# Writing out the loops of every engine in a two-layer graph kernel

## The chip, the cores and the metric

The kernel runs on one core of a Trainium2 chip. The metric is the device time of one execution in microseconds. The engines of a core are TensorE (PE in the rows: matmuls, with PEld for the weight loads that overlap them), VectorE (DVE), ScalarE (ACT), GpSimd (POOL) and SyncE (SP), which here only starts transfers. Each engine runs a program of its own; they meet at semaphores.

## What is computed

`x` is 8192 x 256, `adj` is 8192 x 8192 (sparse in values, stored dense, 256 MB in float32), `weight` is 256 x 256. `_layernorm` has no scale or shift.

```python
def _L0_gnn_ref(x, support, weight):
    bw = jnp.sign(weight)
    ba = jnp.maximum(jnp.sign(x), 0.0)
    xw = ba @ bw.T
    return jax.nn.relu(support @ xw)

def _L1_gnn_ref(cur, incidence_m):
    mask = incidence_m > 0
    head = mask.astype(incidence_m.dtype)
    head = head / jnp.maximum(jnp.sqrt(jnp.sum(head * head, axis=-1, keepdims=True)), 1e-12)
    inc = incidence_m + head
    return (inc @ cur) / jnp.sum(inc, axis=-1, keepdims=True)

h = jnp.maximum(_layernorm(x, axis=-1), 0.0)
x = x + _L0_gnn_ref(h, adj, L0_gnn_weight)
h = jnp.maximum(_layernorm(x, axis=-1), 0.0)
x = x + _L1_gnn_ref(h, adj)
```

## The kernel before

The 8192 rows are cut into G = 16 groups of 512 (four tiles of 128). For a group, the 8192 columns of `adj` are walked in NB = 32 batches of 256 (JB = 2 blocks of 128), and a batch arrives as one transposed block of 128 x 1024 float32, 512 KB. SyncE loads these blocks into the ring `adj_ring` of 8 slots, once over for layer 1 and once more for layer 2: 1024 loads. A load waits until the block that held its slot has been used up.

There are three stages.

- **Products** (lines 584 to 617): for each group `means` (4-byte matmuls against `averaging`, line 587), `make_binary` on VectorE (409), `products` (597), and a copy into `feats` by ScalarE (243).
- **Layer 1** (`group1` on each engine): for each batch ScalarE rounds the block into `hi_ring` (line 250), VectorE makes the mask (425) and the remainder into `lo_ring` (428), and TensorE multiplies `batch1`: 8 matmuls of 258 columns with hi (628), in every second batch 16 narrow ones for the masks (634), and 8 with lo (640). The rings hi and lo are PARTS = 4 deep. Beside the batches runs the chain that finishes the group before: sums (440, 443), layernorm statistics, roots, `h`. A group waits at its start for its accumulator bank, which was released by the sums of the group before the last.
- **Layer 2** (`group2`): VectorE makes `inc` from `adj` (530, 539), ScalarE rounds it to hi (346), GpSimd takes the remainder (232), and TensorE multiplies `batch2`: 8 matmuls of 512 columns with hi (677) and 4 with lo (683). The group before is turned back (692) and finished (546) beside it.

Every engine's program is written out for the first groups and in part for the last, and has hardware loops (`Fori`) between them. The body of a loop is two groups in the layers (the banks and buffers alternate), four in the products stage, one in SyncE's program, and four batches in GpSimd's. In a body each wait that depends on the group counts against a register, and addresses into `feats`, `x` and `out` are computed in registers.

| engine | loops (line), times round |
|---|---|
| TensorE | products (609) 2, layer 1 (659) 7, layer 2 (708) 7 |
| VectorE | products (416) 3, layer 1 (519) 7, layer 2 (575) 7 |
| ScalarE | products (240) 8, layer 1 (329) 6, layer 2 (391) 6 |
| SyncE | products (191) 3, layer 1 (200) 15, layer 2 (211) 15 |
| GpSimd | layer 2 (229) 128 |

On TensorE the loop of layer 1 begins with group 2, that of layer 2 with group 1.

Of the kernel before, what the change touches and what calls it, by code (L numbers as in the profile page):

```python
# [31 lines left out]
PARTS = 4  # L32
INCS = 2
XTS = 4
# [4 lines left out]
def two_layers(nc, x, x_t, adj_p, w_t, out):  # L39
# [3 lines left out]
    G = N // GW  # L43
    NB = J // JB
    K1 = G * NB
# [16 lines left out]
    with ExitStack() as ctx:  # L62
# [86 lines left out]
        def mean_bank(q):  # L149
            return ps[:, q, :]  # L150

        def xw_banks(q):
            return ps[:, 2 + 2 * q:4 + 2 * q, :]
# [21 lines left out]
        @block.sync  # L175
        def _(sp):
            sp.dma_start(w_raw, wt_v).then_inc(w_in, 16)

            def load_adj(g, b):
                sp.dma_start(adj[:, b % SLOTS, :], adj_p[bass.ds((g * NB + b) * P, P), :]  # L180
                             ).then_inc(adj_in[b % SLOTS], 16)

            def load_xt(c, q):
                sp.dma_start(xt_buf[q].rearrange("p (k e) -> p k e", k=KD),
                             xt_v[:, :, bass.ds(c * GW, GW)]).then_inc(xt_in[q], 16)

            for q in range(XTS):
                load_xt(q, q)
            for b in range(PARTS):
                load_adj(0, b)  # L190
            with sp.Fori(1, G // XTS) as i:
                for q in range(XTS):
                    sp.wait_ge(binary_ready, XTS * (i - 1) + q + 1)
                    load_xt(XTS * i + q, q)
            for b in range(PARTS, SLOTS):
                load_adj(0, b)
            for b in range(SLOTS, NB):
                sp.wait_ge(lo_ready, b - SLOTS + 1)
                load_adj(0, b)
            with sp.Fori(1, G) as g:  # L200
                for b in range(NB):
                    sp.wait_ge(lo_ready, g * NB + b - SLOTS + 1)
                    load_adj(g, b)

            for b in range(NB):
                if b < SLOTS:
                    sp.wait_ge(lo_ready, K1 + b - SLOTS + 1)
                else:
                    sp.wait_ge(inc_ready, JB * (b - SLOTS + 1))
                load_adj(0, b)  # L210
            with sp.Fori(1, G) as g:
                for b in range(NB):
                    sp.wait_ge(inc_ready, JB * (g * NB + b - SLOTS + 1))
                    load_adj(g, b)

        @block.gpsimd
        def _(pool):
            nc.gpsimd.memset(avg[:], 1.0 / D).then_inc(consts, 1)  # L218
            nc.gpsimd.memset(ones[:], 1.0).then_inc(consts, 1)
            nc.gpsimd.memset(feats[:, :, 2 * D:ROW].bitcast(F32), 1.0).then_inc(consts, 1)  # L220
            nc.gpsimd.memset(deg[:], 0.0).then_inc(parts_free, PARTS)
            nc.gpsimd.memset(deg2[:], 0.0).then_inc(acc_free, 2)
            nc.gpsimd.memset(ncol[:], 0.0).then_inc(consts, 1)  # L223
            nc.gpsimd.memset(eye[:], 1.0).then_inc(eye_ones, 1)  # L224
            pool.wait_ge(eye_ones, 1)
            nc.gpsimd.affine_select(eye[:], eye[:], [[-1, P]], ALU.is_equal, 0.0, base=0,  # L226
                                    channel_multiplier=1).then_inc(consts, 1)

            with pool.Fori(0, K1 // PARTS) as n:  # L229
                for s in range(PARTS):  # L230
                    pool.wait_ge(hi_ready, K1 + PARTS * n + s + 1)  # L231
                    nc.gpsimd.tensor_tensor(lo[:, s, :], inc[:, s % INCS, :], hi[:, s, :].bitcast(F32),  # L232
                                            ALU.subtract).then_inc(lo_ready, 1)

        @block.scalar
        def _(act):
            act.wait_ge(w_in, 16)
            nc.scalar.activation(sgn_w[:], w_raw, ACT.Sign).then_inc(sign_ready, 1)

            with act.Fori(0, G // 2) as i:  # L240
                for q in range(2):
                    act.wait_ge(xw_ready, 2 * i + q + 1)
                    nc.scalar.activation(feats[:, bass.ds((2 * i + q) * TILES, TILES), D:2 * D],  # L243
                                         xw_banks(q).rearrange("p b (t d) -> p (b t) d", d=D),
                                         ACT.Copy).then_inc(xw_stored, 1)
# [45 lines left out]
            def group1(g, q, chain=True, first_chain=False, last=False):  # L291
                c, cq = g - 1, 1 - q
                for b in range(NB):
                    split1(g, b)
                    if chain:
                        if b == 13:
                            take_roots(c)
                        if b in (18, 20, 22, 24):
                            take_h(c, cq, (b - 18) // 2)
                        if b == 23:  # L300
                            store_norms(c, cq, first=first_chain)
                        if b == 26:
                            h_high(c, cq)
                        if b == 30:
                            store_h_lo(c)
                    if last and b % 4 == 3 and b > 4:
                        load_h_lo(b // 4 - 1)
                if chain and not last:
                    act.wait_ge(x1_stored, 16 * g)
                    load_x(g + 1, cq)  # L310
# [15 lines left out]
            load_x(1, 1)  # L326
            group1(0, 0, chain=False)
            group1(1, 1, first_chain=True)
            with act.Fori(1, G // 2 - 1) as i:
                for q in range(2):  # L330
                    group1(2 * i + q, q)
            group1(G - 2, 0)
# [55 lines left out]

            group2(0, 0, first=True)
            group2(1, 1, second=True)  # L390
            with act.Fori(1, G // 2 - 1) as i:
                for q in range(2):
                    group2(2 * i + q, q)
            group2(G - 2, 0, norms=1)
# [7 lines left out]
        def _(dve):  # L402

            def make_binary(c, rounds, q):
                dve.wait_ge(xt_in[q], 16 * rounds)
                dve.wait_ge(mean_ready, c + 1)
                if not isinstance(c, int) or c >= 2:
                    dve.wait_ge(xw_ready, c - 1)
                nc.vector.tensor_tensor(binary[:, q % 2, :, :],  # L409
                                        xt_buf[q].rearrange("p (k e) -> p k e", k=KD),  # L410
                                        mean_bank(q % 2)[:, None, :].broadcast_to([P, KD, GW]),
                                        ALU.is_gt).then_inc(binary_ready, 1)

            for q in range(XTS):
                make_binary(q, 1, q)
            with dve.Fori(1, G // XTS) as i:
                for q in range(XTS):
                    make_binary(XTS * i + q, i + 1, q)
            dve.wait_ge(binary_ready, G)
# [96 lines left out]

            group1(0, 0, chain=False)
            group1(1, 1, first_chain=True)
            with dve.Fori(1, G // 2) as i:
                for q in range(2):  # L520
                    group1(2 * i + q, q)

# [49 lines left out]
            group2(0, 0, first=True)  # L572
            dve.wait_ge(stats, G * STEPS)
            group2(1, 1)
            with dve.Fori(1, G // 2) as i:
                for q in range(2):
                    group2(2 * i + q, q)
            finish2(G - 1, 1)
# [2 lines left out]
        def _(pe):  # L581
            mm = nc.tensor.matmul

            def means(rounds, q):
                pe.wait_ge(xt_in[q], 16 * rounds)
                for k in range(KD):
                    ins = mm(mean_bank(q % 2), avg[:], xt_buf[q][:, k * GW:(k + 1) * GW],  # L587
                             start=k == 0, stop=k == KD - 1)
                ins.then_inc(mean_ready, 1)

            def products(c, q):
                pe.wait_ge(binary_ready, c + 1)
                if not isinstance(c, int) or c >= 2:
                    pe.wait_ge(xw_stored, c - 1)
                for t in range(TILES):
                    for k in range(KD):
                        ins = mm(xw_banks(q % 2)[:, t // 2, (t % 2) * D:(t % 2 + 1) * D],  # L597
                                 binary[:, q % 2, k, t * P:(t + 1) * P], sgn_w[:, k, :],
                                 start=k == 0, stop=k == KD - 1)
                ins.then_inc(xw_ready, 1)  # L600
# [5 lines left out]
            for q in range(XTS):  # L606
                products(q, q)
                means(1 + (q + 2) // XTS, (q + 2) % XTS)
            with pe.Fori(1, G // XTS - 1) as i:
                for q in range(XTS):  # L610
                    products(XTS * i + q, q)
                    means(i + 1 + (q + 2) // XTS, (q + 2) % XTS)
# [43 lines left out]

            group1(0, 0, chain=False, reuse=False)
            group1(1, 1, reuse=False)
            with pe.Fori(1, G // 2) as i:
                for q in range(2):  # L660
                    group1(2 * i + q, q)

# [42 lines left out]
            pe.wait_ge(acc_free, 2 + G)  # L705
            group2(0, 0, first=True)
            pe.wait_ge(norm_taken, G)
            with pe.Fori(0, G // 2 - 1) as i:
                group2(2 * i + 1, 1)
                group2(2 * i + 2, 0)  # L710
            group2(G - 1, 1)
# [22 lines left out]
```

## Time and profile before

| | us |
|---|---|
| median of 3 runs | 2679.02 (2677.35 to 2680.66) |
| profiled execution, own time | 2677.25 |
| its span, first to last instruction | 2675.3 |

| engine | busy us | share of the span | instructions |
|---|---|---|---|
| TensorE matmuls | 2617.6 | 98% | 18768 |
| TensorE weight loads | 2306.5 | 86% | 18768 |
| VectorE | 2319.3 | 87% | 3520 |
| ScalarE | 1179.5 | 44% | 1187 |
| GpSimd | 1234.0 | 46% | 524 |

The products stage ends at about 56 us, layer 1 at about 1213 us, layer 2 at the end. Register and branch instructions are not counted as busy; time in which an engine waited for nothing that the profile knows is called "issue". TensorE's clock is shown as a share of its full 2.4 GHz: 1.00 or, at the lower level of 1.2 GHz, 0.5; a window's figure is the mean.

### The profile page before, as it was taken

How to read it: one execution, taken by the hardware profiler on the slowest of the kernel's cores; microseconds unless marked ns; L12 is line 12 of the kernel's file. 1: busy time of each engine (PE TensorE's matmuls, PEld its weight loads, DVE VectorE, ACT ScalarE, POOL GpSimd, SP SyncE). 2: the span in 40 equal slices, each digit the busy share in tenths (PEclk: the TensorE clock that was granted, in tenths of full speed). 3: DMA queues.
4: the chain of work that ended last, by engine and by line, in shares of the span. 5: the costliest groups of instructions: out<-in, count | busy, mean ns of one | idle time of the engine just before them, and what ended most of it. 6: DMA issues, size and time to landing. Idle time of an engine off the chain costs nothing.

```text
span 2675.3 us, 53550 instructions
## 1 busy us (share of the span) xinstructions
PE 2617.6 (98%) x18768; PEld 2306.5 (86%) x18768; DVE 2319.3 (87%) x3520; ACT 1179.5 (44%) x1187; POOL 1234.0 (46%) x524
## 2 busy tenths in 40 slices
PE   8999999999999999998999999999999999999999
PEld 5999999999999999996888788888887887888887
DVE  4888988898888788889988889888898898889886
ACT  3455545454545454553433334343343333433333
POOL 0000000000000000006988888888888888888886
PEclk9999999999999999999999999999999999999999
DMA  7788878787878788796666656665666666665652
GB/s 241 248 264 266 263 238 267 232 267 249 268 239 267 244 264 265 230 336 227 213 212 196 204 192 212 199 204 189 208 207 200 199 199 203 200 204 196 205 195 97
DMA packets 204266, 602.46 MB, mean 225 GB/s; under 512 B 18368, under 2 KB 66816, under 8 KB 204032
## 3 DMA queue, kind: packets, MB, share of 16 engines
q1 hardware_dynamic: 152080, 545.59, 62.1%
q10 hardware_dynamic: 51952, 53.52, 6.1%
q8 instruction: 176, 2.88, 0.4%
q14 instruction: 58, 0.48, 0.1%
HBM read 574.36 MB, written 24.67 MB: 224 GB/s over the span
## 4 chain that ended last, share of the span: by engine, by line
PE 53%; issue 46%; POOL 1%; DVE 0%; ACT 0%; POOLq 0%; DVEq 0%
PE ps L677 35%; PE ps L683 17%; POOL lo_ring L232 1%; PE ps L692 1%; DVE x_group L546 0%; ACT h_group L352 0%; DVEq L62 0%; POOLq L231 0%; POOLq L229 0%; POOL averaging L218 0%; POOL feats L220 0%; POOL norm_columns L223 0%; PE ps L646 0%; POOL identity L224 0%; POOL identity L226 0%
## 5 line engine op out<-in xcount | busy, mean ns | idle before, releaser
L232 POOL TENSOR_TENSOR lo_ring<-inc_ring,hi_ring 128x1024 fp32r<-128x1024 f32 x512 | 1232.8, 2410 | 1425.8 <-ACT hi_ring L346 1424.4
L677 PE MATMUL ps<-hi_ring,feats 128*128 128x512 f32 x4096 | 1040.4, 396 | 10.6 <-ACT hi_ring L346 5.0
L677 PEld LDWEIGHTS ps<-hi_ring,feats 128*128 128x128 f32 x4096 | 769.8, 188 | 196.5 <-issue 10.0
L346 ACT ACTIVATE hi_ring<-inc_ring 128x1024 fp32r<-128x1024 f32 x512 | 543.5, 1062 | 881.2 <-PE ps L683 567.2
L250 ACT ACTIVATE hi_ring<-adj_ring 128x1024 fp32r<-128x1024 f32 x512 | 542.5, 1061 | 544.9 <-PE ps L640 524.5
L539 DVE TENSOR_TENSOR inc_ring<-adj_ring,ps 128x512 f32<-128x512 f32 x1024 | 657.4, 683 | 104.6 <-POOL lo_ring L232 103.1
L530 DVE SCALAR_TENSOR_TENSOR ps<-adj_ring,ps 128x512 f32<-128x512 f32 x1024 | 659.1, 689 | 17.9 <-issue 15.4
L428 DVE TENSOR_TENSOR lo_ring<-adj_ring,hi_ring 128x1024 fp32r<-128x1024 f32 x512 | 624.1, 1219 | 11.4 <-ACT hi_ring L250 11.4
L628 PE MATMUL ps<-feats,hi_ring 128*128 128x258 f32 x4096 | 582.9, 285 | 33.1 <-DVE sums L443 14.8
L640 PE MATMUL ps<-feats,lo_ring 128*128 128x258 f32 x4096 | 601.1, 289 | 0.0
L628 PEld LDWEIGHTS ps<-feats,hi_ring 128*128 128x128 f32 x4096 | 533.5, 192 | 34.7 <-issue 33.6
L683 PE MATMUL ps<-lo_ring,feats 128*128 128x512 f32 x2048 | 558.1, 394 | 0.7 <-POOL lo_ring L232 0.7
L640 PEld LDWEIGHTS ps<-feats,lo_ring 128*128 128x128 f32 x4096 | 529.3, 191 | 0.2 <-DVE lo_ring L428 0.2
L425 DVE TENSOR_SCALAR inc_ring<-adj_ring 128x1024 bf16<-128x1024 f32 x512 | 353.1, 690 | 146.4 <-PE ps L640 142.8
L683 PEld LDWEIGHTS ps<-lo_ring,feats 128*128 128x128 f32 x2048 | 385.0, 188 | 90.4 <-POOL lo_ring L232 1.5
L634 PE MATMUL ps<-ones,inc_ring 128*128 128x2 bf16 x4096 | 141.6, 164 | 0.0
L634 PEld LDWEIGHTS ps<-ones,inc_ring 128*128 128x128 bf16 x4096 | 119.3, 96 | 11.6
L546 DVE SCALAR_TENSOR_TENSOR x_group<-ps,inv_degree,x_group 128x256 f32<-128x256 f32 x64 | 26.6, 478 | 36.5 <-PE ps L692 36.5
L258 ACT ACTIVATE h_group<-x_group,ln_shift,inv_root 128x256 f32<-128x256 f32 x64 | 37.5, 586 | 0.0
L243 ACT ACTIVATE feats<-ps 128x1024 f32 x16 | 16.4, 1025 | 31.0 <-PE ps L597 31.0
L409 DVE TENSOR_TENSOR h_group<-inc_ring,ps 128x1024 bf16<-128x1024 f32 x8 | 9.8, 1221 | 19.0 <-PE ps L587 19.0
L448 DVE BATCH_NORM_STATS2 bn_parts<-x_group 128x6 f32<-128x256 f32 x64 | 23.9, 415 | 0.0
(48 smaller groups left out, 264.8 us busy)
## 6 DMA issues: line engine op xcount, KB each, us to landing
adj_ring<-adj_packed SPq DMA_DIRECT2D x1024, 512.0 KB, 4.3
x_group<-x ACTq DMA_DIRECT2D x16, 512.0 KB, 8.6
x_scratch<-x_group ACTq DMA_DIRECT2D x16, 512.0 KB, 6.4
x_group<-x_scratch ACTq DMA_DIRECT2D x16, 512.0 KB, 5.0
out<-x_group ACTq DMA_DIRECT2D x16, 512.0 KB, 5.4
hlo_scratch<-h_lo ACTq DMA_DIRECT2D x15, 512.0 KB, 5.7
feats<-hlo_scratch ACTq DMA_DIRECT2D x7, 1024.0 KB, 8.4
inc_ring<-x_t SPq DMA_DIRECT2D x8, 512.0 KB, 3.9
```

The costliest lines, as they stand in the source:

```text
L232: nc.gpsimd.tensor_tensor(lo[:, s, :], inc[:, s % INCS, :], hi[:, s, :].bitcast(F32), ALU.subtract).then_inc(lo_ready, 1)
L250: nc.scalar.activation(hi[:, b % PARTS, :], adj[:, b % SLOTS, :], ACT.Copy).then_inc(hi_ready, 1)
L346: nc.scalar.activation(hi[:, b % PARTS, :], inc[:, b % INCS, :], ACT.Copy).then_inc(hi_ready, 1)
L425: nc.vector.tensor_scalar(masks[:, b % PARTS, :], adj[:, b % SLOTS, :], 0.0, None, ALU.is_gt).then_inc(mask_ready, 1)
L428: nc.vector.tensor_tensor(lo[:, b % PARTS, :], adj[:, b % SLOTS, :], hi[:, b % PARTS, :].bitcast(F32), ALU.subtract).then_inc(lo_ready, 1)
L530: nc.vector.scalar_tensor_tensor(out=u_ps[:, j, :], in0=adj[:, b % SLOTS, tiles[j]], scalar=0.0, in1=norm_ps(q), op0=ALU.is_gt, op1=ALU.mu ...
L539: nc.vector.tensor_tensor(inc[:, b % INCS, tiles[j]], adj[:, b % SLOTS, tiles[j]], u_ps[:, j, :], ALU.add).then_inc(inc_ready, 1)
L628: mm(acc1(q, t, 0, D + 2), hi[:, b % PARTS, at:at + P], feats[:, JB * b + j, D:ROW], start=b == 0 and j == 0, stop=False, skip_group_check ...
L634: mm(acc1(q, t % TILES, D + 2, D + 4), masks[:, s % PARTS, t * P:(t + 1) * P], ones[:], start=False, stop=False, skip_group_check=True)
L640: ins = mm(acc1(q, t, 0, D + 2), lo[:, b % PARTS, at:at + P], feats[:, JB * b + j, D:ROW], start=False, stop=False, skip_group_check=True)
L677: mm(acc2_t(q, f), feats[:, JB * b + j, at:at + P], hi[:, b % PARTS, j * GW:(j + 1) * GW], start=b == 0 and j == 0 and part == 0, stop=Fal ...
L683: ins = mm(acc2_t(q, f), feats[:, JB * b + j, f * P:(f + 1) * P], lo[:, b % PARTS, j * GW:(j + 1) * GW], start=False, stop=False, skip_gro ...
```

## The change

Each `Fori` becomes a Python `for` over the same numbers, so that the program of each engine holds every group of both layers one after another, and each register in an address or a wait becomes a constant. Nothing else is edited; the two conditions on `isinstance(c, int)` are simplified, since `c` is now always a number.

```diff
@@ sync
-            with sp.Fori(1, G // XTS) as i:
+            for i in range(1, G // XTS):
                 for q in range(XTS):
                     sp.wait_ge(binary_ready, XTS * (i - 1) + q + 1)
                     load_xt(XTS * i + q, q)
...
-            with sp.Fori(1, G) as g:
+            for g in range(1, G):
                 for b in range(NB):
                     sp.wait_ge(lo_ready, g * NB + b - SLOTS + 1)
                     load_adj(g, b)
...
-            with sp.Fori(1, G) as g:
+            for g in range(1, G):
                 for b in range(NB):
                     sp.wait_ge(inc_ready, JB * (g * NB + b - SLOTS + 1))
                     load_adj(g, b)
@@ gpsimd
-            with pool.Fori(0, K1 // PARTS) as n:
+            for n in range(0, K1 // PARTS):
@@ scalar
-            with act.Fori(0, G // 2) as i:
+            for i in range(0, G // 2):
...
-            with act.Fori(1, G // 2 - 1) as i:
+            for i in range(1, G // 2 - 1):
                 for q in range(2):
                     group1(2 * i + q, q)
...
-            with act.Fori(1, G // 2 - 1) as i:
+            for i in range(1, G // 2 - 1):
                 for q in range(2):
                     group2(2 * i + q, q)
@@ vector
-                if not isinstance(c, int) or c >= 2:
+                if c >= 2:
                     dve.wait_ge(xw_ready, c - 1)
...
-            with dve.Fori(1, G // XTS) as i:
+            for i in range(1, G // XTS):
...
-            with dve.Fori(1, G // 2) as i:
+            for i in range(1, G // 2):
                 for q in range(2):
                     group1(2 * i + q, q)
...
-            with dve.Fori(1, G // 2) as i:
+            for i in range(1, G // 2):
                 for q in range(2):
                     group2(2 * i + q, q)
@@ tensor
-                if not isinstance(c, int) or c >= 2:
+                if c >= 2:
                     pe.wait_ge(xw_stored, c - 1)
...
-            with pe.Fori(1, G // XTS - 1) as i:
+            for i in range(1, G // XTS - 1):
...
-            with pe.Fori(1, G // 2) as i:
+            for i in range(1, G // 2):
                 for q in range(2):
                     group1(2 * i + q, q)
...
-            with pe.Fori(0, G // 2 - 1) as i:
+            for i in range(0, G // 2 - 1):
                 group2(2 * i + 1, 1)
                 group2(2 * i + 2, 0)
```

The first place is TensorE at the end of the body of its loop in layer 1 (the last two batches, then the jump back or, the last time, on into layer 2). Before:

```order
L628 MATMUL ps<-feats,hi_ring 128x258 x8
L640 MATMUL ps<-feats,lo_ring 128x258 x8
L624 REGISTER_ALU
L628 MATMUL ps<-feats,hi_ring 128x258 x8
L634 MATMUL ps<-ones,inc_ring 128x2 x16
L640 MATMUL ps<-feats,lo_ring 128x258 x8
L659 REGISTER_ALU
L659 COMPARE_AND_BRANCH
```

After, the same place on TensorE between groups 3 and 4, the second half being the first batches of group 4:

```order
L628 MATMUL ps<-feats,hi_ring 128x258 x8
L634 MATMUL ps<-ones,inc_ring 128x2 x16
L640 MATMUL ps<-feats,lo_ring 128x258 x8
L628 MATMUL ps<-feats,hi_ring 128x258 x8
L640 MATMUL ps<-feats,lo_ring 128x258 x8
L628 MATMUL ps<-feats,hi_ring 128x258 x8
L634 MATMUL ps<-ones,inc_ring 128x2 x16
L640 MATMUL ps<-feats,lo_ring 128x258 x8
```

No matmul has moved; the register instruction of each batch and the pair at the jump are gone.

The second place is VectorE at the end of the body of its loop in layer 2. Before:

```order
L538 ISA
L539 TENSOR_TENSOR inc_ring<-adj_ring,ps 128x512
L538 REGISTER_ALU
L539 TENSOR_TENSOR inc_ring<-adj_ring,ps 128x512
L575 REGISTER_ALU
L575 COMPARE_AND_BRANCH
```

After, VectorE in the midst of layer 2:

```order
L530 SCALAR_TENSOR_TENSOR ps<-adj_ring,ps 128x512 x2
L539 TENSOR_TENSOR inc_ring<-adj_ring,ps 128x512 x2
L530 SCALAR_TENSOR_TENSOR ps<-adj_ring,ps 128x512 x2
L539 TENSOR_TENSOR inc_ring<-adj_ring,ps 128x512 x2
L530 SCALAR_TENSOR_TENSOR ps<-adj_ring,ps 128x512 x2
```

Here too only register instructions and the jump are gone, and pairs of line 539 now follow each other directly. SyncE's and GpSimd's programs become one row each: 1020 loads of blocks behind the products stage, and 512 subtractions.

## Rows read from the trace of the kernel before

**Rows 1.** The page: busy us (share of the span) x instructions, by engine.
```profile
PE 2617.6 (98%) x18768; PEld 2306.5 (86%) x18768; DVE 2319.3 (87%) x3520; ACT 1179.5 (44%) x1187; POOL 1234.0 (46%) x524
```

**Rows 2.** Waits: engine, line, waited for; us in total, times, longest us.
```profile
PEld ps L628 <- issue: 33.6, 7, 6.2
...
DVE ps L530 <- issue: 15.4, 6, 2.7
PE ps L628 <- DVE sums L443: 14.8, 3, 5.0
...
PEld ps L597 <- issue: 8.5, 29, 0.6
```

**Rows 3.** Timeline, layer 1: start, us, engine, line, operation [idle us before].
```profile
339.48 1.79 PEld L628 LDWEIGHTS ps<-feats,hi_ring 128*128 128x128 f32 x8 [3.94 <-issue]
484.90 1.79 PEld L628 LDWEIGHTS ps<-feats,hi_ring 128*128 128x128 f32 x8 [5.01 <-issue]
1067.09 1.79 PEld L628 LDWEIGHTS ps<-feats,hi_ring 128*128 128x128 f32 x8 [5.21 <-issue]
...
339.49 2.08 PE L628 MATMUL ps<-feats,hi_ring 128*128 128x258 f32 x8 [3.74 <-issue]
341.37 1.77 PE L640 MATMUL ps<-feats,lo_ring 128*128 128x258 f32 x8
...
196.71 1.11 PE L628 MATMUL ps<-feats,hi_ring 128*128 128x258 f32 x8
```

**Rows 4.** Windows, line 628 (last: all engines): length, busy, PEclk, DMA share, GB/s.
```profile
56.60:127.26 70.66, 36.69 (x257) 0.98 0.78 249
127.26:196.71 69.45, 35.86 (x257) 1.00 0.80 259
196.71:266.15 69.44, 35.86 (x257) 1.00 0.81 268
266.15:339.49 73.34, 35.86 (x257) 1.00 0.82 269
339.49:410.49 71.00, 36.81 (x256) 0.98 0.76 246
...
992.47:1067.09 74.62, 35.86 (x256) 1.00 0.82 266
1067.09:1139.19 72.10, 37.62 (x256) 0.96 0.71 235
1139.19:1213.06 73.87, 35.96 (x256) 1.00 0.96 342
...
56.60:1139.19 1082.59, 1056.37 (x11534) 1044.35 (x11535) 934.24 (x1285) 557.58 (x581) 0.00 (x0) 0.98 0.78 255
```

**Rows 5.** The same windows in layer 2, line 677: groups 1, 9 and 14.
```profile
1312.49:1402.52 90.03, 64.74 (x256) 1.00 0.64 207
...
2035.02:2126.12 91.10, 65.03 (x257) 1.00 0.61 195
...
2487.73:2577.78 90.05, 64.76 (x257) 1.00 0.60 205
```

**Rows 6.** Timeline of layer 2 where VectorE's loop jumps back.
```profile
1574.84 1.29 DVE L530 SCALAR_TENSOR_TENSOR ps<-adj_ring,ps 128x512 f32<-128x512 f32 x2 [2.63 <-issue]
...
1575.39 2.02 PE L677 MATMUL ps<-hi_ring,feats 128*128 128x512 f32 x8
...
1578.57 4.80 POOL L232 TENSOR_TENSOR lo_ring<-inc_ring,hi_ring 128x1024 fp32r<-128x1024 f32 x2 [2.21 <-ACT hi_ring L346]
```

**Rows 7.** DMA queues of kind instruction: packets, MB, share of 16 engines.
```profile
q8 instruction: 176, 2.88, 0.4%
q14 instruction: 58, 0.48, 0.1%
```

**Rows 8.** Groups by line: busy us, mean ns, idle before (GpSimd 1312:2577, ScalarE 60:1139).
```profile
L232 POOL TENSOR_TENSOR lo_ring<-inc_ring,hi_ring 128x1024 fp32r<-128x1024 f32 x450 | 1082.7, 2409 | 186.5 <-ACT hi_ring L346 186.1
...
L250 ACT ACTIVATE hi_ring<-adj_ring 128x1024 fp32r<-128x1024 f32 x479 | 508.5, 1062 | 510.2 <-PE ps L640 501.5 <-ACT norm_turned L272 8.7
```

## The prediction

> **What bounds the kernel now.** The first view is the table of busy time: TensorE works 2617.6 us of a span of 2675.3 us, and the next engine, VectorE, 2319.3 us [rows 1]. So the time is TensorE's work plus 57.7 us in which it does none, and an edit that changes no arithmetic can only act on those 57.7 us, or on the clock at which the work runs. The second view is the list of waits, for TensorE alone. Its weight loads (which run ahead of the matmuls, so their idle time is the cleanest) stood 33.6 us in 7 pieces at line 628 "for issue", that is for nothing another engine or a transfer owed them; the longest, 6.2 us, is the start of layer 1 [rows 2]. The other six are 33.6 - 6.2 = 27.4 us. The third view, the timeline of TensorE, tells where they lie: 339.48, 484.90 and on to 1067.09 us, always some 145 us apart, which is two groups of 512 rows [rows 3]. The body of the loop at line 659 is two groups, it runs seven times, and it jumps back six times: six pieces, six jumps.
>
> The fourth view cuts layer 1 into its groups, each window from the first hi matmul of a group to that of the next [rows 4]. Groups 1 and 2 take 69.45 and 69.44 us. Group 1 is written out already, group 2 is the first in the loop, entered without a jump back: loop instructions and waits on registers cost nothing there, and line 628 goes on at 196.71 us with no idle time noted before it [rows 3]. Group 3, which ends at the first jump back, takes 73.34 us; group 4, which follows the jump, 71.00 us, though nothing in it waits. Its first 16 matmuls took 2.08 + 1.77 us where 8 take 1.11 us in the steady state [rows 3], and the granted clock of that window is 0.98 against 1.00 [rows 4]: after an idle time of 3.9 us TensorE restarts at the lower of its two clocks (1.2 instead of 2.4 GHz). The jump is paid twice, in idle time and in slow matmuls.
>
> **The change part by part.** The arithmetic, the waits' meanings, the order of every engine and all buffers stay; the pieces of order shown above differ by branches and register instructions alone. What goes is 13 jumps back on TensorE (one in the products stage, six in each layer) and those of the other engines.
>
> *Layer 1, TensorE.* From the first hi matmul at 56.60 us to group 15 at 1139.19 us lie 15 groups in 1082.59 us. With no jump back I give group 0 its 70.66 us and the 14 others 69.45 us: 1042.96 us. Gain 39.6 us. By parts: 27.1 us are the excess of the groups that end in a jump (73.34 - 69.45 = 3.9 for the first, up to 74.6 - 69.45 = 5.2), which agrees with 27.4 us from the list of waits, and 12.5 us are the slow restart (71.00 - 69.45 = 1.55 us in the first case, 72.10 - 69.45 = 2.65 us in the last, at a clock of 0.96) [rows 4]. All of it is on the path, since TensorE has nothing else to do in it. Group 15 (73.87 us) leaves the loop without a jump back and holds the loads of h's low parts and the passage to layer 2; I leave it as it is.
>
> *Layer 2, TensorE.* Groups 1 to 14 run from 1312.49 to 2577.78 us: 1265.29 us. Group 1, ahead of any jump, takes 90.03 us, and group 14, behind the last, 90.05 us; the longest one behind a jump takes 91.10 us [rows 5]. 14 x 90.03 = 1260.4 us: gain 4.9 us. It is an eighth of layer 1's because TensorE's matmuls here have 512 columns instead of 258 and what is queued lasts longer while the sequencer is away; the clock stays at 1.00. Group 0 (it holds the last normalisation) and group 15 were never in a loop of TensorE.
>
> *Products stage.* One jump back on TensorE in a body of 40 matmuls; its matmuls' weight loads waited for issue 29 times, 0.6 us at most [rows 2]. I cost it at nothing; the bounds are 0 and 0.6 us.
>
> *VectorE, ScalarE, GpSimd, SyncE.* VectorE's jumps back in layer 2 are seen: 2.63 us idle for issue at 1574.84 us. They are covered: GpSimd resumes 2.21 us late at 1578.57 us, but TensorE's next matmuls start at 1575.39 us with no idle time [rows 6], because the rings of hi and lo are four batches deep. Removing them gives nothing. What these engines get in exchange is a longer program. Two queues fetch code: 176 packets, 2.88 MB in all, and 58 packets, 0.48 MB [rows 7], so code is already streamed, 16.4 KB and 8.3 KB at a time. TensorE's body is far larger than such a block, so most of its stream is straight code now, and groups 1 and 2 show that crossing a block costs it nothing. ScalarE, GpSimd and SyncE are different: their loops may stay resident now and will be fetched throughout. What one crossing may cost them I bound by 0 and by VectorE's 2.63 us for a jump, the nearest row. In front of that stands cover: ScalarE idles 501.5 us of layer 1 waiting for TensorE (1.05 us a batch), GpSimd 186.5 us of 1265 in layer 2 (0.41 us a batch) [rows 8], each up to four batches ahead of its reader, and SyncE loads eight slots ahead. A single 2.63 us is hidden in all three. I take 0 and keep 5 us for the range.
>
> The sum: 39.6 + 4.9 = **44.5 us** off the profiled execution's 2677.25 us (span 2675.3 us), 2632.8 us. The median of the runs is 1.8 us above that execution, so the forecast for the median is 2679.0 - 44.5 = 2634.5, say **2634 us**, 1.7% less.
>
> **A rule weighed.** The trace has 3.9 to 5.2 us of idle weight loading at each jump back of layer 1 [rows 3]. The Trainium skill, "Advanced Engine Details and Errata", section Control Flow Timing, gives a compare-and-branch about 108 ns; an estimate from that page for 13 jumps is 1.4 us, which would leave 2678 us. That is the border rival in full, below, with its 2%. The Trainium skill, "Runtime: NRT & Kernel Launch", section Instruction fetch mechanics, say that a taken branch whose target is outside the fetched window must wait for its code, and the rows side with that. No run here yet shows that the idle time is a fetch.
>
> **The rivals.**
> *The stall belongs to the border between groups, not to the jump.* The list of waits gives three of the six pieces to "DVE sums L443", 14.8 us [rows 2], the release of the accumulator bank. If those were real, 15.4 us of idle time and some 6.8 us of slow restart would stay: gain 22 us, 2657 us. If all six were, nothing would be gained and the time would be 2679 us. Against it: the bank was released a whole group earlier (a group waits for the sums of the group before the last), and the borders inside the loop body (group 4 to 5 at 410.49 us) have no idle time. 3% for the first, 2% for the second.
>
> *Layer 1 runs into the supply of adjacency blocks, and the kernel gets slower.* The pauses let SyncE's queue refill the ring of eight slots. Layer 1 drew 255 GB/s on average; a steady 69.45 us a group needs 265, the mean of groups 1 to 3 [rows 4]. The point of decision: if no more than 255 GB/s could be sustained, the groups would take 1082.59 / 15 = 72.2 us, as now, and the gain of layer 1 would be gone; at 245 GB/s they take 75.1 us, 15 x 2.9 = 44 us more than now, 2718 us with layer 2's gain. Against it: groups 1 to 3 moved 259, 268 and 269 GB/s in a row without one wait for a block, and group 15 moved 342 GB/s. 3%.
>
> *Fetching shows on the engines that were resident.* A crossing costs 2.63 us and some meet a moment without cover, say six of the crossings of ScalarE, GpSimd and SyncE (as built their programs come to 255 KB, 31 blocks of 8.3 KB): 16 us, with restarts at the lower clock at worst 20, so 2650 to 2654 us. For it: nothing in this trace shows ScalarE streaming. Against it: the cover above, and VectorE, which streams its code in layer 2, waited for issue just six times, once for each jump [rows 2]. 6%.
>
> **How the numbers follow.** 86% for the forecast, whose own range is 2629 (all bounds in favour, and the products stage) to 2640 us (5 us of uncovered fetches). That alone would hold 8 in 10; since the third rival starts where it ends, half of that rival's price is taken in as well: 2628 to 2648 us. Within 0.2% of 2679 us (5.4 us, about what a measurement can tell) is the border rival in full: 2%. Slower by more is the supply rival: 3%. Faster: 95%.
>
> **What would show it.** In the profile after, weight loads at line 628 should wait for issue once (about 6 us, at the start of layer 1); group k of layer 1 should start 69.45 us after group k-1 throughout; layer 2's first matmul should come at about 1173 us instead of 1213.06; the granted clock of layer 1 should be 1.00 in every group from 1 to 14; VectorE's 2.6 us gaps in layer 2 should be gone with no effect; packets of the first code queue should fall from 176, since nothing is fetched twice. Idle time at 145 us steps would refute the jump as cause; waits for adjacency blocks, the supply; waits for hi at line 628, the streaming of ScalarE.

## The result and the profile after

| | before | after |
|---|---|---|
| median us | 2678.18 (2675.71 to 2680.66, 4 runs) | 2637.09 (2635.34 to 2640.67, 4 runs) |
| profiled execution, its span us | 2677.25, 2675.3 | 2635.34, 2633.6 |
| ratio of the times | | 0.9848, 95% interval 0.9831 to 0.9865 |

The written-out program is 1.5% faster: 41.1 us by the medians, 41.7 us by the two spans. Forecast were 44.5 us and 2634 us. Wherever a ratio stands below with two numbers behind it, these are its 95% interval.

The page of the changed kernel: busy time by engine, and the two queues that fetch code (packets, MB, share), which answer to [rows 1] and [rows 7].

```profile
PE 2604.3 (99%) x18768; PEld 2296.7 (87%) x18768; DVE 2321.3 (88%) x3520; ACT 1180.6 (45%) x1187; POOL 1235.0 (47%) x524
...
q8 instruction: 147, 2.41, 0.4%
q14 instruction: 71, 0.58, 0.1%
```

TensorE runs the same 18768 matmuls and stands for 29 us instead of 58. Its busy time fell by 13 us too, with no matmul removed; that is about the 12.5 us that the groups behind the jumps had lost at the lower clock. The first queue moved 147 packets instead of 176, the second 71 instead of 58.

The list of waits of the changed kernel, the lines that answer to [rows 2]:

```profile
PEld ps L628 <- issue: 5.9, 1, 5.9
```

One piece at line 628 is left, the start of layer 1; the six others are gone, and with them all waits of line 628 for "DVE sums L443" and VectorE's six waits for issue at line 530. The windows by group of layer 1 (line 628) in the changed kernel, against [rows 4]: groups 0, 1, 3, 4, 5, 14 and 15.

```profile
56.20:127.80 71.60, 37.35 (x256) 0.96 0.76 247
127.80:197.25 69.45, 35.86 (x256) 1.00 0.80 260
266.69:336.13 69.44, 35.86 (x256) 1.00 0.82 266
336.13:405.58 69.45, 35.86 (x257) 1.00 0.82 263
405.58:475.02 69.44, 35.86 (x257) 1.00 0.82 272
1030.56:1099.99 69.43, 35.85 (x256) 1.00 0.83 263
1099.99:1175.25 75.26, 35.96 (x256) 0.99 0.96 343
```

Every group from 1 to 14 takes what groups 1 and 2 took before, at the full clock. The most useful view for all that follows cuts TensorE's program into four stretches: groups 0 to 14 of layer 1, group 15 with the passage, group 0 of layer 2, and groups 1 to 14 of layer 2. In the kernel before, first profile (columns: length, TensorE busy, PEclk, DMA share, GB/s; the second row was among the rows above and is 73.87 us):

```profile
56.60:1139.19 1082.59, 1056.37 (x11534) 0.98 0.78 255
...
1213.06:1312.49 99.43, 93.71 (x386) 0.97 0.63 211
1312.49:2577.78 1265.29, 1262.57 (x5490) 1.00 0.62 201
```

and in the changed kernel:

```profile
56.20:1099.99 1043.79, 1043.79 (x11534) 1.00 0.82 264
1099.99:1175.25 75.26, 70.13 (x771) 0.99 0.96 343
1175.25:1275.50 100.25, 94.75 (x386) 0.96 0.63 209
1275.50:2536.11 1260.61, 1260.61 (x5489) 1.00 0.62 201
```

In the first and last of them TensorE is now busy from end to end: there is nothing left that a loop could have cost. 38.8 us went from layer 1, 4.7 us from layer 2, and the two stretches between are 2.2 us longer.

### The profile page after: what moved, and what is told of

It reads as the page before. It is cut to its first block, busy times and chain, and to the rows that moved or that the text cites. A ratio compares the mean times of both kernels' runs of the same rounds, so it can differ in the third digit from the quotient of the medians.

```text
span 2633.6 us, 46727 instructions
## 1 busy us (share of the span) xinstructions
PE 2604.3 (99%) x18768; PEld 2296.7 (87%) x18768; DVE 2321.3 (88%) x3520; ACT 1180.6 (45%) x1187; POOL 1235.0 (47%) x524
## 4 chain that ended last, share of the span: by engine, by line
PE 97%; DVE 2%; issue 1%; DMA 1%; ACT 0%; ACTq 0%; DVEq 0%; SPq 0%
PE ps L677 35%; PE ps L640 19%; PE ps L628 18%; PE ps L683 18%; PE ps L634 4%; PE ps L587 1%; PE ps L692 1%; PE ps L597 1%; DVE inc_ring L539 0%; DVE ps L530 0%; DMA hlo_scratch<-h_lo 0%; DMA inc_ring<-x_t 0%; DMA x_group<-x 0%; DVE lo_ring L428 0%; DVE degree L487 0%
## 5 line engine op out<-in xcount | busy, mean ns | idle before, releaser
L628 PE MATMUL ps<-feats,hi_ring 128*128 128x258 f32 x4096 | 575.3, 283 | 6.7 <-ACT hi_ring L250 6.7
L628 PEld LDWEIGHTS ps<-feats,hi_ring 128*128 128x128 f32 x4096 | 527.1, 189 | 7.2 <-issue 5.9
L546 DVE SCALAR_TENSOR_TENSOR x_group<-ps,inv_degree,x_group 128x256 f32<-128x256 f32 x64 | 26.5, 477 | 36.9 <-PE ps L692 36.9
L243 ACT ACTIVATE feats<-ps 128x1024 fp32r<-128x1024 f32 x16 | 16.4, 1026 | 31.1 <-PE ps L597 31.1
```

The costliest lines, as they stand in the source:

```text
L628: mm(acc1(q, t, 0, D + 2), hi[:, b % PARTS, at:at + P], feats[:, JB * b + j, D:ROW], start=b == 0 and j == 0, stop=False, skip_group_check ...
```

## The experiments

Twelve kernels. "Excess" is the length of a stretch over that of the changed kernel (1043.79 us in layer 1, 1260.61 us in layer 2). The theory: a jump back on TensorE costs because its target must be fetched again. The first rivals: other engines' loops or register waits hold it up; the border between groups; any jump. A jump back over a whole body of the kernel before is called far, one over a few instructions near. A "block" of code is one packet of the first code queue, 16384 bytes: the changed kernel's trace has 37605 instructions on TensorE and 147 such packets, which makes 256 instructions a block.

### Which engine

`e1_tensor_only` is the kernel before with TensorE's three loops written out, and `e2_others_only` the changed kernel with TensorE's three loops put back:

```diff
 e1, @block.tensor alone
-            with pe.Fori(1, G // XTS - 1) as i:
+            for i in range(1, G // XTS - 1):
...
-            with pe.Fori(1, G // 2) as i:
+            for i in range(1, G // 2):
...
-            with pe.Fori(0, G // 2 - 1) as i:
+            for i in range(0, G // 2 - 1):
```

> Only TensorE's program is written out; the loops of VectorE, ScalarE, GpSimd and SyncE stay. Theory (the cost is TensorE's own jumps back): all of the gain, 41 us off the kernel before, with VectorE's 2.6 us gaps of layer 2 still there and covered. Rival (the other engines' jumps or waits on registers hold TensorE up at the same borders): clearly less, 10 to 30 us, and idle time left on TensorE at 145 us steps.

> TensorE keeps its three loops, all other engines are written out. Theory: within 3 us of the kernel before, and the six idle pieces of 3.9 to 5.2 us at line 628 stay. Rival (others hold TensorE up): 10 to 30 us faster. Rival (fetching shows on engines that were resident): some us slower than before.

`e1_tensor_only`: 2636.66 us, ratio to before 0.9852 (0.9834 to 0.9869), the same as the changed kernel. `e2_others_only`: 2675.17 us, ratio 0.9993 (0.9983 to 1.0002): no difference that was measured. The stretches of e1, and of e2 (layer 1, layer 2):

```profile
56.25:1099.74 1043.49, 1043.49 (x11534) 1.00 0.81 264
...
1275.08:2535.69 1260.61, 1260.61 (x5489) 1.00 0.62 202
```

```profile
56.15:1138.69 1082.54, 1056.74 (x11534) 0.98 0.79 255
...
1316.47:2578.29 1261.82, 1261.46 (x5490) 1.00 0.62 202
```

VectorE's gap at its jump is still there in e1, in the list of waits, and costs nothing:

```profile
DVE ps L530 <- issue: 14.6, 6, 2.7
```

So the whole gain is TensorE's. Six VectorE gaps of up to 2.7 us alone leave layer 2 at 1260.61 us to the hundredth. And code streamed throughout on VectorE, ScalarE, GpSimd and SyncE (71 packets of the second queue in e2) delays nothing that was measured.

### Which layer

`e3_layer1_loop_back` and `e4_layer2_loop_back` are the changed kernel with one loop of TensorE put back each:

```diff
 e3, @block.tensor
-            for i in range(1, G // 2):
+            with pe.Fori(1, G // 2) as i:
 e4, @block.tensor
-            for i in range(0, G // 2 - 1):
+            with pe.Fori(0, G // 2 - 1) as i:
```

> The changed kernel with TensorE's loop of layer 1 put back, nothing else. Theory: 39 to 40 us slower than the changed kernel (six pieces of idle time, 27 us, and six slow restarts, 12 us), layer 2 as in the changed kernel. If the size of the terms is wrong, the groups of layer 1 show by how much.

> The changed kernel with TensorE's loop of layer 2 put back, nothing else. Theory: 4 to 5 us slower than the changed kernel. If VectorE's jumps back had a part in the 4.9 us that the sum gave to layer 2, then less, 1 to 3 us, since VectorE is written out here.

e3: 2677.47 us, ratio to before 1.000 (0.9991 to 1.001): 40.4 us slower than the changed kernel. e4: 2634.52 us, ratio 0.9843 (0.9826 to 0.9859), not slower at all, where 4 to 5 us were expected. The two stretches with the loops, first e3's layer 1, then e4's layer 2, and e4's first code queue:

```profile
56.85:1141.98 1085.13, 1056.56 (x11535) 0.98 0.78 254
```

```profile
q8 instruction: 110, 1.80, 0.3%
```

```profile
1277.96:2538.57 1260.61, 1260.61 (x5489) 1.00 0.61 201
```

In e4 TensorE jumps back six times over 1636 instructions at no cost. The packets tell why: 110 against 147 are 37 fewer, about six rounds of a body of 6.4 blocks. The body was fetched once and kept. The kernel before has the same body and fetched it each time (176 packets). What differs is what stands ahead of it, and so where it begins; e9 and e10, below, test that.

### The border, or the jump

`e5_loop_shifted` puts the border of TensorE's loop in layer 1 into the middle of a group, `e6_four_group_body` makes the body twice as long:

```diff
 e5, @block.tensor
-            for i in range(1, G // 2):
-                for q in range(2):
-                    group1(2 * i + q, q)
+            first, second = range(NB // 2), range(NB // 2, NB)
+            group1(2, 0, part=first)
+            with pe.Fori(1, G // 2 - 1) as i:
+                group1(2 * i, 0, part=second)
+                group1(2 * i + 1, 1)
+                group1(2 * i + 2, 0, part=first)
+            group1(G - 2, 0, part=second)
+            group1(G - 1, 1)
 e6, @block.tensor
+            for q in range(2):
+                group1(2 + q, q)
+            with pe.Fori(1, G // 4) as i:
+                for q in range(4):
+                    group1(4 * i + q, q % 2)
```

> The changed kernel with a loop on TensorE in layer 1 whose border lies in the middle of a group: body = second half of group 2i, group 2i+1, first half of group 2i+2, six times round, five jumps back. If the jump makes the stall: five pieces of idle time of 3.5 to 5.2 us, each 35 us after the start of groups 4, 6, 8, 10 and 12, none at their starts, and about 33 us more than the changed kernel. If the border between groups made it (bank release, sums): no idle time in mid-group.

> The changed kernel with a loop of four groups per body on TensorE in layer 1, three times round from group 4: two jumps back instead of six. A cost per jump: two stalls, at the starts of groups 8 and 12, 13 us more than the changed kernel. A cost that goes with groups walked in a loop (registers, waits): 12 groups of it, nearly all of 39 us.

e5: 2665.14 us (ratio 0.9959, 0.9944 to 0.9974). TensorE in the timeline of e5, at the start of group 4 and in its middle (start, us, engine, line, operation, idle us before):

```profile
336.08 1.11 PE L628 MATMUL ps<-feats,hi_ring 128*128 128x258 f32 x8
337.03 1.14 PE L640 MATMUL ps<-feats,lo_ring 128*128 128x258 f32 x8
...
374.08 1.44 PE L628 MATMUL ps<-feats,hi_ring 128*128 128x258 f32 x8 [3.18 <-issue]
```

The stall moved with the jump, 38 us into the group, and left the border clean. Its excess in layer 1 is 1070.25 - 1043.79 = 26.5 us for five jumps, 5.3 us each, less than the 33 us expected; idle pieces were 3.0 to 3.5 us. e6: 2648.09 us (0.9891, 0.9848 to 0.9934), layer 1:

```profile
55.45:1114.18 1058.73, 1049.84 (x11534) 0.99 0.80 260
```

14.9 us of excess for two jumps (13 us were expected), though 12 groups still run in a loop. The cost goes by the jump, and groups in a loop are free. Over e3, e5 and e6 a far jump costs 5.3 to 7.5 us of layer 1, idle time and slow restart together.

### A jump without a fetch

`e7_near_jumps_8` and `e8_near_jumps_40` add tiny loops to the changed kernel, where the kernel before has its far jumps:

```diff
             def group1(g, q, chain=True, reuse=True):
+                if g >= 4 and g % 2 == 0:
+                    with pe.Fori(0, 8):        (40 in e8)
+                        pe.wait_ge(acc_free, g + 1)
                 pe.wait_ge(acc_free, g + 1)
```

> The changed kernel with a tiny loop, one register instruction and a jump, 8 times round, at the starts of groups 4, 6, 8, 10, 12 and 14 of layer 1 on TensorE: 7 jumps back each, over three instructions. If a jump costs by itself what it costs in the kernel before, 7 x 3.9 = 27 us per place, 160 us in all. If what costs is fetching the code at a far target: 7 jumps of 0.1 to 0.2 us, about 1 us per place, most of it behind matmuls already queued: 0 to 6 us in all and little idle time.

> The same tiny loops, 40 times round: 39 near jumps per place. Fetch theory: 4 to 8 us of pause per place without any code to fetch, so idle time of 3 to 7 us, and behind it the same slow restart at the lower clock (1.5 to 2.7 us) as behind a far jump: the restart belongs to the idle time and not to the jump. If the restart belonged to the far jump, the first matmuls behind these pauses would run at full speed.

e7: 2650.13 us (ratio to before 0.9898, 0.9856 to 0.9941). e8: 2733.74 us (1.0211, 1.0165 to 1.0256). At the start of group 4 in e7, then in e8 (the name "ACT hi_ring" in the first is only the semaphore that the waiting matmul carries; ScalarE had written that buffer before 336 us, and the tiny loop ended at 338.4 us):

```profile
335.76 1.19 PE L640 MATMUL ps<-feats,lo_ring 128*128 128x258 f32 x8
338.60 1.77 PE L628 MATMUL ps<-feats,hi_ring 128*128 128x258 f32 x8 [1.64 <-ACT hi_ring L250]
```

```profile
334.56 1.19 PE L640 MATMUL ps<-feats,lo_ring 128*128 128x258 f32 x8
349.16 2.06 PE L628 MATMUL ps<-feats,hi_ring 128*128 128x258 f32 x8 [13.41 <-issue]
```

32 more rounds made the pause 13.41 - 1.64 = 11.8 us longer: 0.37 us for a round of a wait, a register instruction and a jump. That is two to four times what I expected, and e7's 15.9 us of excess (1059.72 us in layer 1) is a miss against 0 to 6. But a round costs an eighth or less of a far jump's idle time (3.0 to 5.2 us), so the jump itself is not what costs. Seven rounds are 2.6 us and left 1.6 us of idle time: as an estimate, about 0.9 us is covered by matmuls already queued. The group behind such a pause, first in e8, then in two places of e7, one at the lower and one at the full clock:

```profile
349.16:420.37 71.21, 36.93 (x257) 0.97 0.70 230
```

```profile
338.60:409.59 70.99, 70.99 (x770) 0.98 0.78 250
480.79:550.31 69.52, 69.52 (x770) 1.00 0.79 260
```

No code was fetched again here, and the restart at 1.2 GHz is there all the same: 1.4 to 2.7 us behind each of e8's six pauses of 13.4 us, and 1.5 us behind three of e7's six pauses of 1.6 us, the three others going on at full clock. The restart belongs to the idle time.

### Where the body begins

`e9_before_moved_64` is the kernel before, `e10_layer2_loop_moved_192` is e4, each with idle instructions on TensorE between the layers (two such waits make one instruction):

```diff
+            for _ in range(128):        (384 in e10)
+                pe.wait_ge(consts, 5)
             pe.wait_ge(acc_free, 2 + G)
             group2(0, 0, first=True)
```

> The kernel before with all its loops, and 64 idle instructions on TensorE between the layers, so that the body of its layer 2 loop (6.4 blocks of code) begins a quarter of a block later. Theory: a jump costs only where the body doesn't fit what TensorE holds; this body spans 7 or 8 blocks depending on where it begins, and e4_layer2_loop_back (no cost, 110 packets of code) had 7. Then this shift makes it stay: packets of the first code queue fall from 176 to about 140, groups 1 to 14 of layer 2 take 90.03 to 90.05 us each although VectorE still jumps back, and the time falls by 3 to 5 us. Rival (where the body lies has no part): 176 packets and 4 to 5 us of excess in layer 2 as before.

> e4_layer2_loop_back with 192 idle instructions on TensorE ahead of layer 2, which moves the same loop body by three quarters of a block. Theory: it now spans 8 blocks and is fetched again in each round: packets rise from 110 to about 150, and layer 2 shows 0.5 to 2 us of excess on TensorE's jumps back (as in e2_others_only, 1.1 us). Rival: 110 packets and no excess, as before the shift.

e9: 2673.21 us, ratio 0.9989 (0.9976 to 1.0002), so the time alone does not show it, but the trace does. Code queue and layer 2 of e9, then both of e10:

```profile
q8 instruction: 122, 2.00, 0.3%
```

```profile
1310.71:2571.32 1260.61, 1260.61 (x5490) 1.00 0.62 201
```

```profile
q8 instruction: 165, 2.70, 0.4%
```

```profile
1283.64:2546.48 1262.84, 1261.84 (x5489) 1.00 0.63 202
```

Both went as forecast in kind. With 64 more instructions ahead of it the body stays (122 packets) and layer 2 has no excess, with VectorE's jumps still in place. With 192 the body that stayed in e4 is fetched in each round (165 packets) and 2.2 us of excess are back, where 0.5 to 2 us were expected. The packets were misjudged both times, 140 and 150: six rounds of a body of 6.4 blocks are 38, but 54 packets went from the kernel before to e9 and 55 came from e4 to e10. So each far jump of this loop draws nine packets, two to three more than the body it runs. (e10's 192 instructions also made a pause of 19.8 us between the layers, which is why its time, 2645.47 us, says nothing of layer 2.) By the built programs the body, 6.39 blocks of 256 instructions, begins 0.44 of a block into one in the kernel before, 0.69 in e9, 0.60 in e4 and 0.35 in e10: it stays at 0.60 and 0.69 and not at 0.35 and 0.44. One unknown offset of 0.40 to 0.56 blocks makes it span 7 blocks in the first pair and 8 in the second. (Counted in the traces instead, the body begins at 0.48, 0.73, 0.71 and 0.46; the pairs are the same and the offset would be 0.29 to 0.52.) That reading, 7 fit and 8 don't, explains all four; the offset itself was not measured. Layer 1's body has 3146 instructions, 12.3 blocks, and was fetched again in every run that had it.

The traces also hold the jumps themselves, by the line of the `Fori` on TensorE's sequencer: how often the compare-and-branch ran, and its shortest, median and longest duration in ns. The shortest is the last round of a loop, in which it isn't taken. The kernel before in layer 1 and in layer 2, then layer 2 of e9, e4 and e10, then the tiny loops of e7:

```profile
L659 PEldq COMPARE_BRANCH  x7: 76/5179/5987, 334.4 to 1208.9; - x7
L708 PEldq COMPARE_BRANCH  x7: 76/4058/4659, 1488.5 to 2573.7; - x7
...
L710 PEldq COMPARE_BRANCH  x7: 76/208/223, 1486.7 to 2567.3; - x7
L708 PEldq COMPARE_BRANCH  x7: 76/208/240, 1454.0 to 2534.5; - x7
L710 PEldq COMPARE_BRANCH  x7: 76/3927/4522, 1459.7 to 2542.4; - x7
...
L650 PEldq COMPARE_BRANCH  x48: 76/208/237, 335.7 to 1046.6; - x48
```

A branch that isn't taken is 0.08 us, one back into held code 0.21 us, and the twelve far ones of the two layers before are 3.9 to 6.0 us each. In each of those twelve a packet of the first code queue moves (336.78 us, for 0.97 us, within the branch from 334.42 to 339.13 us), and in e4 and e9 none moves at the six jumps of layer 2. That is the fetch seen directly, and the wait stands in the first profile already. The packet takes about 1 us of the 4 to 6; what fills the rest is open.

`e11_small_body` turns this to use, in layer 1:

```diff
+                loop = range(4, 20) if g > 1 else ()
                 for b in range(NB):
-                    batch1(g, b, q)
+                    if b not in loop:
+                        batch1(g, b, q)
+                    elif b == loop[0]:
+                        with pe.Fori(1, 5) as n:
+                            for s in range(PARTS):
+                                batch1(g, s, q, base=PARTS * n)
```

> The changed kernel, but batches 4 to 19 of groups 2 to 15 of layer 1 run on TensorE in a loop of four batches (some 206 instructions, under one block), four times round: 42 jumps back where the kernel before has 6. Theory (a jump back into code that is still held costs 0.37 us of TensorE's sequencer, and queued matmuls cover that): groups stay at 69.4 to 69.8 us, the time within 5 us of the changed kernel, the clock at 1.00, packets of code about 117. Rival (each jump costs what is seen at far ones): 42 x 6 us, about 250 us more. Between them: 42 x 0.37 us, 16 us, if nothing covers it.

2636.54 us, ratio to before 0.984 (0.9823 to 0.9858), the changed kernel's time. Its code queue and layer 1:

```profile
q8 instruction: 116, 1.90, 0.3%
```

```profile
55.77:1099.72 1043.95, 1043.95 (x11535) 1.00 0.83 264
```

42 jumps back, waits on registers and addresses in registers, and not one pause: TensorE is busy for all of 1043.95 us. Single jumps of 0.37 us are covered by queued matmuls. Six far jumps cost 39 to 42 us in the same stretch. No tried version beats the changed kernel; e1 and e11 equal it with shorter programs.

### The kernel before once more

> The kernel before once more, for a second profile. Two questions. The forecast was 2.8 us too large, by three stretches that no loop of TensorE touches: group 0 of layer 1 (70.66 us before, 71.60 after), group 15 (73.87, 75.26) and group 0 of layer 2 (99.43, 100.25). If they vary by execution, this profile differs from the first by 1 us or more in at least one of them; if the change lengthens them, they repeat within 0.3 us. And layer 2: if jumps of VectorE and TensorE together make its excess of 4.7 us, it repeats above 3.5 us, where e2_others_only (TensorE's alone) had 1.2 us and e10_layer2_loop_moved_192 2.2 us.

Its four stretches (execution 2679.42 us, span 2677.5 us):

```profile
56.38:1141.98 1085.60, 1058.15 (x11535) 0.98 0.76 254
1141.98:1217.51 75.53, 71.37 (x771) 0.98 0.94 330
1217.51:1317.71 100.20, 92.70 (x386) 0.98 0.63 216
1317.71:2579.97 1262.26, 1261.70 (x5489) 1.00 0.60 202
```

Against the first profile, group 15 is 1.7 us longer, group 0 of layer 2 0.8 us, and group 0 of layer 1 1.2 us (71.81 us, from 56.38 to 128.19 us). That answers the first question: all three vary between executions of the same kernel, by about as much as the change seemed to lengthen them. Layer 2's excess is 1.7 us here, not 4.7, which was to repeat above 3.5 us if jumps of VectorE and TensorE together made it: that idea falls.

## Why the prediction held, and where it was off

**What bounds, and where the idle time lies.** Right. Idle time at 145 us steps was TensorE's own: e1 takes all of it away, e2 none, and e5 moves it by moving the jump. The name "DVE sums L443" in three of six cases was, as argued, only the semaphore that a waiting instruction happened to carry; those waits went with the jumps. The prediction said that no run yet showed the idle time to be a fetch; the branch's own duration of up to 6.0 us in the first trace was the row for it, and was not read.

**Layer 1, 39.6 us.** Right in mechanism and size. Idle time 27.1 us and restarts 12.5 us added to what the windows lost. The profile after gave 38.8 us, e3 gives 41.3 us for putting the loop back, the second profile of before 41.8 us.

**Layer 2, 4.9 us.** The term matched the pair of profiles (4.7 us), but that is luck: it was sized from the same execution that it was then compared with, and the excess varies, 1.2 us in e2, 1.7 us in e12, 2.2 us in e10, 4.7 us in the first profile. The reason given, that what is queued lasts longer, the first trace bears out: behind the start of the far branch TensorE still works 1.3 us in layer 1 and 4.2 us in layer 2, and the branch takes 4.4 to 6.0 us in the one and 3.9 to 4.7 us in the other. So in layer 2 the queue covers nearly all of it, and the little that is left hangs on each branch; in the first profile nearly all of the 4.7 us is lost within 10 us of the ends of the six branches. What I had not seen is that this loop's cost hangs on where its body begins, and that e4 and e9 have none at all.

**Products stage, 0.** Its one jump back took 0.25 us in the first trace, and the change brought forward the start of layer 1 by 0.4 us (56.60 to 56.20 us), no more than it varies: 56.38 us in e12, 55.5 to 56.9 us in the others. No gain was measured.

**The stretches taken as unchanged.** Here the 2.8 us between the forecast span (2675.3 - 44.5 = 2630.8 us) and the profiled one (2633.6 us) were lost. Group 0 took 71.60 us where I kept 70.66 us, less 0.4 us by its earlier start; group 15 75.26 for 73.87; group 0 of layer 2 100.25 for 99.43: 0.94 - 0.40 + 1.39 + 0.82 = 2.75 us. The first profile had caught all three near their short end: over the other profiles without extra pauses group 15 took 74.9 to 78.2 us. A term left out of a sum because "nothing changes there" still carries the luck of its one execution. What makes group 15 vary is open; it holds the reloading of h's low parts.

**Other engines.** VectorE's jumps removed for nothing: right (e1, e9). Streaming on engines that were resident costs nothing: right, by e2, in which only they changed.

**The rule weighed.** The Trainium skill, "Advanced Engine Details and Errata", section Control Flow Timing, has about 108 ns for a compare-and-branch. Measured on TensorE are 208 ns for one taken into held code and 76 ns for one not taken (e7), in a round of 0.37 us. As a price for a loop the page's row is the wrong one to take: e3's far jumps cost 6.9 us each. The Trainium skill, "Runtime: NRT & Kernel Launch", section Instruction fetch mechanics, has the effect, a jump outside the held window must wait for a fetch, and e9, e10 and e11 bear it out. For the window it gives two pages; a body over 6.4 blocks of code stayed in e4 and e9, which goes against that and with the 128 KiB, eight blocks, that the same section gives TensorE's instruction memory.

**The rivals.** The border fell with e5. The supply of blocks did not run short: layer 1 drew 264 GB/s for 1044 us without a pause of TensorE. The third, fetching on resident engines, fell with e2: with only those engines written out the ratio is 0.9993, and layer 2 has 1.2 us of excess, no more than the kernel before.

## What to carry to other kernels

Where TensorE is the bound, look for idle time "for issue" that repeats with the period of a hardware loop, and compare groups inside the loop with groups written out; that difference is the loop's price, restart at the lower clock included. Then look up the loop's line: a compare-and-branch of some us is the wait for code by itself. Before writing everything out, ask whether the body fits what the engine holds: a jump back into held code was free here 42 times in e11, a jump back over 12 blocks or more cost 5.3 to 7.5 us on average. Writing out the bounding engine alone gave the whole gain.

## What the hardware showed that was not expected

- The same loop body of 6.4 blocks was kept or fetched again in each round depending on 64 instructions ahead of it (176 or 122 packets of code, 1.2 to 4.7 or 0 us in layer 2).
- A compare-and-branch on TensorE took 0.08 us not taken, 0.21 us back into held code, and 3.5 to 6.1 us where its target was fetched again.
- A round of a wait, a register instruction and a near jump took 0.37 us of TensorE's sequencer, and about 0.9 us of such rounds at each place was covered by queued matmuls. Behind a far branch the queue lasted 1.3 us in layer 1 and mostly 4.2 us in layer 2.
- Pauses of 1.6 us sent TensorE to the lower clock in three cases of six; pauses of 3.0 us and more inside layer 1 did so each time (e5 and the kernels with the loop of before).
- A full 1044 us and 1261 us of unbroken matmuls ran at a granted clock of 1.00.
